# Scores from rounded query and key parts, both banks normalised on GpSimd, and a new order in the last layer

### Which function is being tuned?

```python
# x (128, 128, 256) float32, adj (128, 128, 128) bool
# layers 0 to 2
q, k, v = split_heads(x @ Wq), split_heads(x @ Wk), split_heads(x @ Wv)   # 4 heads of 64
sim = jnp.einsum('bhid,bhjd->bhij', q, k) * 64 ** -0.5
sim = jnp.where(adj[:, None], sim, neg)
attn = jax.nn.softmax(sim, axis=-1)
o = merge_heads(jnp.einsum('bhij,bhjd->bhid', attn, v))
x = _layernorm(x + o @ Wo + bo)
# layer 3, 8 heads of 32, masked where adj is true
m = x @ map_w.T + map_b
n = heads(m) / norm(heads(m))
cos_adj = (einsum('bhsd,bhtd->bhst', n, n) * (~sm) > 0.1)
scores = where(sm, NEG, heads(m @ q_w.T + q_b) @ heads(m @ k_w.T + k_b) / sqrt(32))
adj_h = cos_adj * softmax(scores) * keep
AxW = (adj_h @ heads(x @ gcn_map_w.T + gcn_map_b)) @ gcn_W.T
x = _layernorm(x + relu(AxW / (adj_h.sum(-1) + 1)))
```

### What does the change do?

- Scores: query and key leave PSUM as a rounded high part (ScalarE) and a low part (VectorE, `q_lo`, `k_lo`), and each fp32 product of 64 rows and 128 columns becomes three rounded products that add up in PSUM.
- GpSimd normalises both banks of probabilities; VectorE keeps the reciprocals.
- ScalarE and VectorE swap banks when the transposed probabilities leave PSUM (`pt0`, `pt1`); VectorE takes its bank in two steps, each with a signal, and TensorE waits for each step by itself. The transposed probabilities lie in another order.
- Last layer: TensorE transposes the next input first, into bank 1, the gates of half 1 go to banks 0 and 3, the third projection comes ahead of the gates of half 0, and sum, statistics and normalising of a stream move into the following half iteration on ScalarE, VectorE and GpSimd, whose orders change too.

```diff
@@ -113,6 +114,8 @@
               for s in range(STREAMS)]
         qt = per_stream("qt", [P, DC, GB * N])
         kt = per_stream("kt", [P, DC, GB * N])
+        qs = [[sb(f"q_hi{s}", [P, DC, GB * N], F32R), sb(f"q_lo{s}", [P, DC, GB * N], F32R)] for s in range(STREAMS)]
+        ks = [[sb(f"k_hi{s}", [P, DC, GB * N], F32R), sb(f"k_lo{s}", [P, DC, GB * N], F32R)] for s in range(STREAMS)]
         v_rows = per_stream("v_rows", [P, GF])
         probs_all = sb("probs_all", [P, STREAMS, GB * H * N])
         probs_t_all = sb("probs_t_all", [P, STREAMS, 2, GB * H * N])
...
@@ -143,7 +146,7 @@
         probs = [probs_all[:, s].rearrange("p (b h j) -> p b h j", b=GB, h=H) for s in range(STREAMS)]
         gates_t = [[probs_t_all[:, s, half].rearrange("p (b h i) -> p b h i", b=GB, h=H) for half in range(2)]
                    for s in range(STREAMS)]
-        probs_t = [gates_t[s][0] for s in range(STREAMS)]
+        probs_t = [probs_t_all[:, s, 0].rearrange("p (g r i) -> p g r i", g=H, r=RG) for s in range(STREAMS)]
 
         flat = {name: [v[s][:].rearrange("p c n -> p (c n)") for s in range(STREAMS)]
                 for name, v in (("m", m_rows), ("sq", square), ("q", qt), ("k", kt))}
...
@@ -151,6 +154,7 @@
 
         psum = [ctx.enter_context(nc.psum_tensor(f"psum{s}", [P, 4, 512], F32)) for s in range(STREAMS)]
         SC0, SC1, WK0, WK1 = range(4)
+        GT_BANK = ((0, 1), (0, 3))
         HP = P // 2
 
         def halves(flat_ap):
...
@@ -367,10 +372,11 @@
                 pool.tensor_scalar(mask_add[s][:], mask_raw[s], -1.0, MASKED, ALU.add, ALU.mult) \
                     .then_inc(mask_ready[s], 1)
 
-            def normalise(it, s):
-                pool.wait_ge(rcp_ready[0][s], it + FULL)
-                pool.tensor_tensor(probs[s][:, 0], probs[s][:, 0], rcp[s][:, 0:H].unsqueeze(2).to_broadcast([P, H, N]),
-                                   ALU.mult).then_inc(probs_ready[0][s], 1)
+            def normalise(it, s, b):
+                pool.wait_ge(rcp_ready[b][s], it + FULL)
+                pool.tensor_tensor(probs[s][:, b], probs[s][:, b],
+                                   rcp[s][:, b * H:(b + 1) * H].unsqueeze(2).to_broadcast([P, H, N]),
+                                   ALU.mult).then_inc(probs_ready[b][s], 1)
 
             def add_bias(it, s, layer):
                 pool.wait_ge(bias_loaded, layer * 16 + 16)
...
@@ -400,9 +406,11 @@
             def attention(before, now, nxt, next_layer):
                 for s, other, ending, summed in ((0, 1, now, before), (1, 0, nxt, now)):
                     if ending is not None:
-                        normalise(ending, other)
+                        normalise(ending, other, 0)
                     if nxt is not None:
                         mask_term(nxt, s)
+                    if ending is not None:
+                        normalise(ending, other, 1)
                     if summed is not None:
                         norm_rows(summed, other)
                     if nxt is not None:
...
@@ -447,19 +455,21 @@
                 pool.tensor_scalar(mask_add[s][:], mask_raw[s], -MASKED, 0.0, ALU.mult, ALU.add) \
                     .then_inc(mask_ready[s], 1)
 
-            def graph(now, nxt):
-                for s in range(STREAMS):
+            def graph(before, now, nxt):
+                for s, other, summed in ((0, 1, before), (1, 0, now)):
+                    if nxt is not None:
+                        graph_masks(nxt, s)
                     if now is not None:
                         output_sum(now, s)
-                    if nxt is not None:
-                        graph_masks(nxt, s)
-                    if now is not None:
-                        norm_rows(ATTN_ITS + now, s)
-
-            graph(None, 0)
-            with pool.Fori(0, NT - 1) as t:
-                graph(t, t + 1)
-            graph(NT - 1, None)
+                    if summed is not None:
+                        norm_rows(ATTN_ITS + summed, other)
+
+            graph(None, None, 0)
+            graph(None, 0, 1)
+            with pool.Fori(1, NT - 1) as t:
+                graph(t - 1, t, t + 1)
+            graph(NT - 2, NT - 1, None)
+            norm_rows(ATTN_ITS + NT - 1, 1)
 
         @block.tensor
         def _(pe):
...
@@ -533,16 +543,17 @@
 
             def scores(it, s):
 
-                pe.wait_ge(q_ready[s], it + FULL)
-                pe.wait_ge(k_ready[s], it + FULL)
+                pe.wait_ge(q_lo_ready[s], it + FULL)
+                pe.wait_ge(k_lo_ready[s], it + FULL)
                 pe.wait_ge(y_ready[s], it + FREED)
                 for c in range(DC):
                     for b in range(GB):
                         o = (c * GB + b) * N
-                        for r in range(RG):
-                            rows = slice(r * DH, (r + 1) * DH)
-                            last = pe.matmul(psum[s][:, SC0 + r, o:o + N], qt[s][rows, c, b * N:(b + 1) * N],
-                                             kt[s][rows, c, b * N:(b + 1) * N], start=True, stop=True)
+                        for i, (qp, kp) in enumerate(SPLIT_PRODUCTS):
+                            for r in range(RG):
+                                rows = slice(r * DH, (r + 1) * DH)
+                                last = pe.matmul(psum[s][:, SC0 + r, o:o + N], qs[s][qp][rows, c, b * N:(b + 1) * N],
+                                                 ks[s][kp][rows, c, b * N:(b + 1) * N], start=(i == 0), stop=(i == 2))
                 last.then_inc(scores_psum[s], 1)
 
             def transpose_probs(it, s):
...
@@ -552,21 +563,21 @@
                     pe.wait_ge(probs_ready[r][s], it + FULL)
                     pe.sem_inc(probs_seen[s], 1)
                     for h in range(H):
-                        last = [transpose_half(s, WK0, r * H + h, probs[s][:, r, h, :], a) for a in range(2)]
+                        last = [transpose_half(s, WK0, h * RG + r, probs[s][:, r, h, :], a) for a in range(2)]
                 for a in range(2):
                     last[a].then_inc(pt_psum[a][s], 1)
 
             def weighted_values(it, s):
 
-                for r in range(RG):
-                    pe.wait_ge(pt_ready[r][s], it + FULL)
+                pe.wait_ge(pt_ready[0][s], it + FULL)
                 for c in range(DC):
+                    pe.wait_ge(pt_ready[1][s], it * DC + c + FULL)
                     for b in range(GB):
                         o = (c * GB + b) * N
                         for r in range(RG):
                             v = b * D + (c * RG + r) * DH
                             last = pe.matmul(psum[s][r * DH:(r + 1) * DH, WK0, o:o + N], v_rows[s][:, v:v + DH],
-                                             probs_t[s][:, r, c * GB + b, :], start=True, stop=True)
+                                             probs_t[s][:, c * GB + b, r, :], start=True, stop=True)
                 last.then_inc(o_psum[s], 1)
 
             def project_out(it, s, layer):
...
@@ -578,6 +589,8 @@
 
             def attention(now, nxt, layer, next_layer):
                 for s, other, ending in ((0, 1, now), (1, 0, nxt)):
+                    if ending is not None:
+                        project_v(ending, other)
                     if nxt is not None:
                         transpose_x(nxt, s)
                     if now is not None:
...
@@ -590,8 +603,6 @@
                         project_qk(nxt, s, next_layer)
                     if now is not None:
                         project_out(now, s, layer)
-                    if nxt is not None:
-                        project_v(nxt, s)
 
             def fuse_weights():
 
...
@@ -621,7 +632,8 @@
             def graph_transpose_x(t, s):
 
                 pe.wait_ge(loaded[s], (ATTN_ITS + t) * 16 + 16)
-                transpose_rows(s, 3, stage[s]).then_inc(xt_psum[s], 1)
+                pe.wait_ge(gate_ready[0][s], t * 2 + FREED)
+                transpose_rows(s, 1, stage[s]).then_inc(xt_psum[s], 1)
 
             def graph_project_m(t, s):
                 pe.wait_ge(xt_hi_ready[s], ATTN_ITS + t + FULL)
...
@@ -675,7 +687,7 @@
 
                 pe.wait_ge(gate_ready[p][s], t * 2 + half + FULL)
                 for i in range(4):
-                    last = pe.transpose(psum[s][:, p, i * N:(i + 1) * N], probs[s][:, p, i, :], ident[:])
+                    last = pe.transpose(psum[s][:, GT_BANK[half][p], i * N:(i + 1) * N], probs[s][:, p, i, :], ident[:])
                 last.then_inc(gt_psum[p][s], 1)
 
             def gated_values(t, s, half):
...
@@ -703,26 +715,24 @@
 
             def graph(now, nxt):
                 for s, other, ending in ((0, 1, now), (1, 0, nxt)):
+                    if nxt is not None:
+                        graph_transpose_x(nxt, s)
                     if now is not None:
                         transpose_gates(now, s, 1, 0)
                     if ending is not None:
                         graph_pairs(ending, other, 0)
                     if now is not None:
```

(170 more changed lines are left out.)

### What did one profiled run look like?

One profiled execution on the slowest core, in us unless ns is written; L12 is line 12 of the kernel. 1 busy time (PEld: TensorE's weight loads), 2 busy tenths in 40 slices (PEclk: granted clock), 3 DMA queues, 4 the chain that ended last, 5 costly groups with the idle time before them and its releaser, 6 DMA issues.

```text
span 2695.9 us, 92155 instructions
## 1 busy us (share of the span) xinstructions
PE 2614.0 (97%) x31532; PEld 2417.6 (90%) x31532; DVE 2078.4 (77%) x6042; ACT 2097.1 (78%) x7617; POOL 1069.6 (40%) x1549
## 2 busy tenths in 40 slices
PE   8999999999999999999999999799999999999997
PEld 7999999999999999999999999688888888888886
DVE  6778777787778778787777778477777777777776
ACT  5777777777777777777777777488888888888886
POOL 3454454454544454544544544122222222222222
PEclk9999999999999999999999999799999999999998
DMA  2212222222222212222122222111111211111120
GB/s 81 66 58 66 66 62 62 66 76 66 62 62 66 66 58 66 64 83 66 61 63 66 62 62 66 46 54 55 54 57 53 60 54 56 57 53 57 53 61 32
DMA packets 231534, 164.68 MB, mean 61 GB/s; under 512 B 79312, under 2 KB 231504, under 8 KB 231504
## 3 DMA queue, kind: packets, MB, share of 16 engines
q1 hardware_dynamic: 231504, 164.31, 20.4%
HBM read 97.14 MB, written 67.11 MB: 61 GB/s over the span
## 4 chain that ended last, share of the span: by engine, by line
PE 93%; DVE 3%; ACT 2%; issue 1%; DMA 0%; SPq 0%; POOL 0%; ACTq 0%; POOLq 0%; DVEq 0%
PE psum L476 56%; PE psum L568 7%; PE psum L544 7%; PE psum L508 6%; PE psum L670 5%; PE psum L678 5%; PE psum L662 2%; PE psum L642 2%; DVE xt_lo L955 2%; ACT xt_hi L766 1%; PE psum L701 1%; PE psum L484 1%; ACT probs_all L882 0%; PE psum L605 0%; DMA raw_w<-in_attn_w 0%
## 5 line engine op out<-in xcount | busy, mean ns | idle before, releaser
L795 ACT ACTIVATE probs_all<-probs_all,neg_max 128x128 f32<-128x128 f32 x1536 | 596.1, 390 | 13.1 <-DVE neg_max L976 2.1
L476 PE MATMUL psum<-xt_hi,w_hi 128*128 128x256 f32 x2304 | 499.9, 298 | 42.6 <-DVE xt_lo L955 37.7
L372 POOL TENSOR_TENSOR probs_all<-probs_all,rcp 128x512 f32<-128x512 f32 x192 | 200.0, 1042 | 704.8 <-DVE rcp L982 704.8
L476 PE MATMUL psum<-xt_lo,w_hi 128*128 128x256 f32 x2304 | 463.2, 283 | 0.0
L476 PE MATMUL psum<-xt_hi,w_lo 128*128 128x256 f32 x2304 | 462.5, 282 | 0.0
L476 PEld LDWEIGHTS psum<-xt_hi,w_hi 128*128 128x128 f32 x2304 | 352.1, 190 | 98.8 <-ACT xt_hi L766 53.1
L396 POOL TENSOR_SCALAR x_new<-y_sum,neg_mean,rstd 128x256 f32<-128x256 f32 x512 | 315.8, 624 | 206.8 <-ACT rstd L818 206.8
L882 ACT ACTIVATE probs_all<-psum,neg_max 128x128 f32<-128x128 f32 x1024 | 366.5, 391 | 21.3 <-DVE neg_max L1094 21.3
L476 PEld LDWEIGHTS psum<-xt_hi,w_lo 128*128 128x128 f32 x2304 | 355.8, 189 | 0.0
L476 PEld LDWEIGHTS psum<-xt_lo,w_hi 128*128 128x128 f32 x2304 | 355.0, 189 | 0.0
L990 DVE COPY probs_t_all<-psum 128x512 f32<-128x512 f32 x192 | 132.9, 692 | 256.9 <-PE psum L508 256.8
(11 more groups left out here) (103 smaller groups left out, 6399.5 us busy)
## 6 DMA issues: line engine op xcount, KB each, us to landing
x_mid<-x_new SPq DMA_DIRECT2D x192, 256.0 KB, 2.1
stage<-x_mid SPq DMA_DIRECT2D x192, 256.0 KB, 2.6
stage<-in_x SPq DMA_DIRECT2D x64, 256.0 KB, 2.7
x_keep<-x_mid SPq DMA_DIRECT2D x64, 256.0 KB, 2.7
out<-x_new SPq DMA_DIRECT2D x64, 256.0 KB, 2.1
mask_words<-in_adj SPq DMA_DIRECT2D x256, 32.0 KB, 2.2
raw_w<-in_attn_w SPq DMA_DIRECT2D x3, 1024.0 KB, 5.6
raw_w<-in_gcn_w SPq DMA_DIRECT2D x1, 1024.0 KB, 6.0
```

The costliest lines, as they stand in the source:

```text
L372: pool.tensor_tensor(probs[s][:, 0], probs[s][:, 0], rcp[s][:, 0:H].unsqueeze(2).to_broadcast([P, H, N]), ALU.mult).then_inc(probs_ready[0 ...
L476: last = pe.matmul(dst, left[a](c), right[b](c), start=(k == 0), stop=(k == n - 1))
L795: last = act.activation(probs[s][:, b, h, :], probs[s][:, b, h, :], ACT.Exp, bias=neg_max[s][:, b * H + h:b * H + h + 1], accum_out=row_su ...
```

### How fast was the old version?

| what | before |
|---|---|
| time, median of 3 (lowest to highest) | 2696.91 us (2690.54 to 2698.2) |
| profiled execution, its own time / span of the trace | 2697.66 us / 2695.9 us |
| TensorE matmuls busy | 2614.0 us, 97%, 31532 instructions |
| TensorE weight loads busy | 2417.6 us, 90% |
| VectorE busy | 2078.4 us, 77% |
| ScalarE busy | 2097.1 us, 78% |
| GpSimd busy | 1069.6 us, 40% |
| TensorE in the chain of work that ended last | 93% |
| VectorE operation on 128x512 float32 with the mask added (L970), mean | 681 ns |
| GpSimd normalising one bank (L372), mean | 1042 ns |

### What happened to the run time?

The kernel now needs 2.2% more time.

| | before | after |
|---|---|---|
| time, median | 2696.22 us (4 runs) | 2753.6 us (2751.27 to 2756.88, 4 runs) |
| ratio, 95% interval | | 1.0217 [1.0201, 1.0232] |
| span of the trace | 2695.9 us | 2751.8 us |
| first to last scores product | 18.4 to 1696.6 us | 18.8 to 1773.4 us |
| attention, to the start of its last weighted-values products | 1705.8 us | 1782.5 us |

So attention became 76.7 us longer and what follows it 20.8 us shorter: +55.9 us in the traces, beside +57.4 us between the medians.

The account below looks back on a forecast made before the run. TensorE was taken to set the time in both stages. From 2697 us, +65 for scores, +10 for low parts and -40 for the last layer gave 2732 us, slower; range 2630 to 2805 us.

Parts of the forecast that it names:

- That weight loads would keep the short rounded products from gaining: Attention scores on TensorE: a 128-column load of about 105 ns can't hide behind 0.06 us of streaming; 0.115 us a pair.
- The scores' term: Attention scores on TensorE: 12 pairs take 1.38 us instead of 1.04 us, +0.34 us times 192, +65 us.
- The rival that short rounded products stream no faster than fp32 ones: Attention scores: pairs take 0.13 us or more and the time passes 2760 us; no chance of its own given.
- The low parts of query and key: Attention: two vector operations of about 0.68 us ahead of the scores, which sometimes wait for them; +10 us allowed.
- The last layer, forecast -40 us: Last layer on TensorE: the first projection's wait goes, -36 us, and gaps get smaller, -40 us together.
- The wait of 0.56 us for the split input: Last layer, first projection: waits for the split of the transposed input each half iteration; hiding it gives 64 x 0.56 = -36 us.
- moving the transposes up costs nothing: Last layer: transposing earlier hides the first projection's wait, -36 us; no cost was set against it.
- The further 4 us that the prediction gave for smaller gaps: Last layer on TensorE: smaller gaps take the gain from -36 us to -40 us.

### Why was the prediction right in its direction, and which terms were mis-sized?

The prediction said slower, 2732 us; measured were 2753.6 us against 2696.2 us, +2.17% [2.01, 2.32].

**The main cause.** The scores of the three attention layers went from 16 to 24 TensorE instructions in each of 192 half iterations. Each brings a 128-column weight load, and the load, not the streaming, sets the pace of the rounded ones: pairs of instructions on the two row halves start 0.11 us apart, as the 16 did before. TensorE is hardly ever idle there (from 200 to 1700 us it is busy 1493 of 1500 us before and 1496 after), so that the slot of the scores (from their start to that of the weighted values), 1.04 us before and 1.46 us after, shows in full: the half iteration went from 8.75 to 9.15 us and attention grew by 76.7 us. With the fp32 scores put back into the changed kernel it took 2683.0 us, and attention in its trace was 71.9 us shorter. With the second and third product streaming only 64 columns it took 2750.9 us, and attention was 3.9 us shorter; with their weights cut to 64 columns it took 2689.8 us, and attention was 64.3 us shorter (one run each).

**That weight loads would keep the short rounded products from gaining** was the prediction's central step, and it held. It was read from loads of 109, 138 and 189 ns for 32, 64 and 128 columns in the trace before, 0.8 to 0.9 ns a column. The prediction took 0.115 us a pair; 0.112 us was measured. In the Trainium skill, "TensorE: Matmul & The Clock Gate", section "LDWEIGHTS (loading the stationary operand)", the time of a load goes by its columns, as P / 1.2 ns, and not by its rows, from which I estimate 107 ns for 128 columns and 53 ns for 64. For these products the trace agrees in the step, 112 ns with 128 columns and 60 ns with 64, and in the rows: loads of 64 rows and of 128 rows, both with 128 columns, take 188 and 189 ns as recorded, which is longer than the step. It doesn't for the transposes, whose loads also have 128 columns:

```profile
L701 PEld LDWEIGHTS psum<-ident,out_t x256: 137/139/230, 1759.7 to 2687.5; 128*128 128x128 f32 x128
```

They took 139 ns as recorded (minimum, median and maximum are shown), where those of the products took 188 ns, and in attention pairs of transposes with such loads and 64 streamed columns step by 0.06 us.

**The scores' term, forecast +65 us, measured +77 us in attention.** What was mis-sized is the slot after, because the one before was misread. The prediction divided the old slot of 1.04 us by eight pairs and took 0.13 us a pair, and gave the new slot nothing but its twelve pairs, 12 x 0.115 = 1.38 us. But a slot also holds a longer first step and the change to the next kind of product. The single starts in the trace before give 0.165 us for the first step, then six of 0.112 us, then 0.205 us from the last pair to the weighted values. After, it is 0.142 us, then ten of 0.112 us, then 0.20 us. Instructions of an fp32 product and of a rounded one therefore follow each other at the same step here, and the change is 24 against 16 of them: 4 more pairs at 0.112 us are 0.45 us, 0.42 us by the slots. The rival that short rounded products stream no faster than fp32 ones, at 0.13 us a pair or more and a time past 2760 us, rested on the same 0.13 us.

**The low parts of query and key, forecast +10 us, measured about 0.** In the changed kernel the low part of the key is ready 0.19 us before the scores start, and no wait for it stands in the trace. The allowance would have been right for a kernel whose VectorE still normalises: with the split scores alone in the kernel before, VectorE was busy 1336 of the same 1500 us instead of 1253, one stream's scores were held, attention was 9.4 us longer than in the changed kernel, and the time was 2780.0 us.

**The last layer, forecast -40 us, measured -16 us, and -21 us with the passage into it.** The wait of 0.56 us for the split input did go: 37.7 us in 64 times before, 3.1 us in 2 times after. The step that failed is that moving the transposes up costs nothing. They had covered something: the copy of the last gates out of PSUM, without which the gated values cannot start. Now the second half of them starts 0.80 us after the first, where it was 0.46 us before, which gives back 0.34 us of the 0.56 us. First to last gated values took 929.1 us before and 912.7 us after, 0.26 us for each of 63 half iterations. The further 4 us that the prediction gave for smaller gaps had no row behind them.

The other 4 us of the 21 lie between the last weighted values and the first gated ones, and they are not the change's. This passage took 50.9 us before and 46.5 us after, but 50.1 us in the changed kernel with fp32 scores and 46.1 us in the kernel before with split scores. Nearly 3 us of it are the clock: the fusing of the weights took 6.60 us before, where the granted clock was 0.54, that is the lower of the two levels (1.2 GHz) for nearly all of it, and 3.69 us after at 1.00 (2.4 GHz). TensorE had come out of gaps of 1.5 to 2.5 us in both.

**The sum came out closer than its terms.** 12 us too little for the scores and 19 us too much gain in the last layer, less the 10 us that the low parts did not cost, are the 21 us between 2732 us and 2753.6 us. That attention as a whole was forecast at 75 us and measured at 77 us is luck: the allowance that was not needed made up for the slot that was too short. The rest of the change is worth a little: with fp32 scores the changed kernel took 0.9964 [0.995, 0.9978] of the time of the kernel before.

**What stays open.** When the scores are short, in the kernel with fp32 scores and in that with 64 weight columns, the mean half iteration is 0.02 and 0.06 us longer than in the kernel before, mostly in the projections. VectorE's low part of the attention output ends 0.2 us before its use there, which is suggestive, but nothing was run to show it. That the wait for the gates takes the place of the one removed is read from the timelines; no kernel was run that changes the last layer alone.

### What carries over to other kernels?

Count TensorE's short products by instructions and weight columns, not by passes or streamed columns. For rounded products with 128 weight columns that stream 128 or fewer, the load set the step here, and three of them cost half as much again as an fp32 product that is recorded as two instructions; with 64 weight columns the same rounded products went at nearly twice the pace. When comparing slots, take the steps inside both, since a longer first step and the passage to the next kind of product (together 0.12 to 0.15 us here) are in each. And when work is moved off a wait, look for what that work covered where it stood.

### What did the runs show of the hardware?

- Two row halves work side by side also in loading: the two loads of a pair, 188 ns each, lie within 0.20 us. In pairs of rounded products the step was 0.11 us with 128 weight columns and 0.06 us with 64, at 128 streamed columns in both.
- An fp32 instruction did not get that gain. The weighted values have 64 weight columns, loads of 137 ns and 128 streamed columns, and their pairs, on the two column halves, step by 0.11 us (0.109 us by the single starts), as the fp32 scores do with 128 weight columns; the rounded ones with 64 weight columns load in 132 to 135 ns and step by 0.06 us. So with 64 weight columns something other than the load holds the fp32 products to 0.11 us; for fp32 with 128 weight columns the runs can't tell which of the two sets the step.
- With 64 instead of 128 streamed columns under a 128-column load, three pairs still took 0.34 us; only the single starts shifted (0.15, 0.08 and 0.11 us), while the loads kept their 0.11 us.
- Loads of 128 columns took 188 to 192 ns for fp32 and rounded products at the full clock, 138 to 142 ns for transposes and 97 ns for the bf16 products of the last layer (means of groups in the trace before).
